# Attention loop of a transformer layer: a second accumulator bank for one head of the pair, and the epilogue's copies reordered

**Profile.** How to read it: one execution, slowest core, us unless ns; L and a number is a source line. 1 busy time by engine, 2 the same in 40 slices (tenths; PEclk the granted TensorE clock), 3 DMA queues, 4 the chain that set the end, 5 groups by cost and what they waited for, 6 DMA issues and landing times. The chain is left out here.

```text
span 4957.4 us, 42107 instructions; the slowest of 8 cores (4895.5 to 4957.4 us)
## 1 busy us (share of the span) xinstructions
PE 2963.7 (60%) x12366; PEld 1064.6 (21%) x12366; DVE 2078.2 (42%) x3552; ACT 1798.5 (36%) x2139; POOL 67.6 (1%) x110
## 2 busy tenths in 40 slices
PE   0000287888876322487887884224885988277577
PEld 0000133212111111232221211111332333033233
DVE  1443333344545344342454454443444444343433
ACT  0000232867765121235776762221221222232322
POOL 0001000000000000000000000000000000100000
PEclk9999987779888655698888886556997999588788
DMA  7665200000000122100000000213111011423231
GB/s 218 229 236 200 67 26 13 1 5 3 3 5 3 62 67 75 56 33 1 3 3 5 3 3 29 77 62 117 51 47 64 39 48 50 140 85 119 85 119 64
DMA packets 152902, 311.66 MB, mean 63 GB/s; under 512 B 65445, under 2 KB 98277, under 8 KB 148582
## 3 DMA queue, kind: packets, MB, share of 16 engines
q1 hardware_dynamic: 134570, 218.76, 13.6%
q0 software_dynamic: 18112, 90.22, 5.2%
HBM read 206.16 MB, written 98.60 MB: 61 GB/s over the span
## 5 line engine op out<-in xcount | busy, mean ns | idle before, releaser
L675 ACT ACTIVATE ptil<-sc,negM 128x1024 bf16<-128x1024 f32 x1024 | 1057.1, 1138 | 376.8 <-PE sc L614 376.1
L683 PE MATMUL accA<-ptil,vres 128*65 128x512 bf16 x1024 | 461.0, 450 | 155.5 <-DVE tmpB L700 154.6
L611 PE MATMUL sc<-qres,kres 64*128 64x512 bf16 x1024 | 431.1, 421 | 43.4 <-ACT ptil L675 4.5
L614 PE MATMUL sc<-qres,kres 64*128 64x512 bf16 x1024 | 440.7, 431 | 0.0
L685 PE MATMUL accB<-ptil,vres 128*65 128x512 bf16 x1024 | 439.9, 430 | 0.0
L1148 PE MATMUL p2a<-w2q,ring 128*128 128x512 bf16 x1024 | 240.6, 399 | 182.5 <-DVE outt L1165 157.3
L693 DVE COPY lbufA<-accA 1x512 f32<-1x512 f32 x64 | 43.8, 685 | 623.3 <-PE accB L685 619.1
L837 PE MATMUL pw<-ident,xqtm 128*128 128x128 bf16 x256 | 32.4, 306 | 413.9 <-DVE xqtm L828 413.9
L974 ACT ACTIVATE hsb<-pcA,convb_s 128x512 bf16<-128x512 f32 x128 | 87.9, 687 | 524.3 <-PE pcA L965 486.4
L941 PE MATMUL pwA<-xqd,w1q 128*128 128x512 bf16 x1024 | 244.8, 382 | 45.0 <-DVE hsc L950 45.0
L159 ACT ACTIVATE stat<-stat 128x1 f32<-128x1 f32 x128 | 26.0, 203 | 667.7 <-DVE stat L154 667.6
(11 more groups left out here) (203 smaller groups left out, 4338.3 us busy)
## 6 DMA issues: line engine op xcount, KB each, us to landing
hs_sp<-hsb SPq DMA_DIRECT2D x64, 512.0 KB, 2.6
ring<-hs_sp SPq DMA_DIRECT2D x8, 4096.0 KB, 16.1
wstg<-w1t SPq DMA_DIRECT2D x8, 2048.0 KB, 9.4
wstg<-w1t POOLq DMA_DIRECT2D x8, 2048.0 KB, 11.8
wstg<-w2t SPq DMA_DIRECT2D x8, 2048.0 KB, 11.5
wstg<-w2t POOLq DMA_DIRECT2D x8, 2048.0 KB, 13.9
xra<-x SPq DMA_DIRECT2D x32, 512.0 KB, 3.9
xrb<-x SPq DMA_DIRECT2D x32, 512.0 KB, 5.3
```

The lines of the kernel that those rows point to most:

```text
L611: TE.matmul(sc[sl][:, 0:512], kc_[0:64, kt * 128:(kt + 1) * 128], qc_[0:64, qc * 512:(qc + 1) * 512], start=True, stop=True, tile_position ...
L614: smmv[g] = st.inc(TE.matmul(sc[sl][:, 512:1024], kc_[64:128, kt * 128:(kt + 1) * 128], qc_[64:128, qc * 512:(qc + 1) * 512], start=True, ...
L675: expv[pl] = ss.inc(S.activation(ptil[pl][:], sc[sl][:], AF.Exp, bias=negM[:, p:p + 1], scale=1.0))
L683: TE.matmul(accA[:], dc4[:, kt, 0:65], ptil[pl][:, 0:512], start=(kt == 0), stop=(kt == NKT - 1))
```

**Timings so far.**

| what | value |
|---|---|
| time, median of 3 runs | 4941.87 us (4939.41 to 5014.85) |
| profiled execution | 4958.99 us |
| its span, slowest core | 4957.4 us (cores: 4895.5 to 4957.4) |
| mean granted TensorE clock, that core | 0.827 of full speed |
| PE busy | 2963.7 us (60%) |
| DVE busy | 2078.2 us (42%) |
| ACT busy | 1798.5 us (36%) |
| first and last Exp of the attention loop | 867.7 and 3012.6 us |

**Task.**

```python
x = x + layernorm(attn(layernorm(x)))        # x: (16, 2048, 1024), 16 heads of 64
x = x + layernorm(ffn(layernorm(x)))         # bit-linear 1024 -> 4096, conv, silu, bit-linear back

def attn(h):
    q, k, v = heads(h @ wq + bq), heads(h @ wk), heads(h @ wv + bv)
    q, k = apply_rope(q, k, cos, sin)
    attn = softmax((q @ k.T) / sqrt(64))      # per head, 2048 x 2048
    return merge(attn @ v) @ wo + bo
```

**Patch.** A fifth PSUM tensor of accumulators, `accA2`, is added; head A's chunks alternate between `accA` and `accA2`, and the first accumulation of a chunk into one of them waits for the epilogue of two chunks ago. Head B keeps its one bank. In the epilogue the two copies that empty `accB` come first and release it on their own; the two of head A follow. The accumulation of head A and that of head B now have a wait each.

```diff
+                accA2 = _ph.enter_context(nc.psum_tensor(_un("accA2"), [65, 512], F32))
...
+                    epivA = [0, 0]
+                    epivB = 0
...
+                        accAd = accA if qc % 2 == 0 else accA2
                         if kt == 0:
-                            sv.wait(TE, epiv)
-                        TE.matmul(accA[:], dc4[:, kt, 0:65], ptil[pl][:, 0:512],
+                            sv.wait(TE, epivA[qc % 2])
+                        TE.matmul(accAd[:], dc4[:, kt, 0:65], ptil[pl][:, 0:512],
                                   start=(kt == 0), stop=(kt == NKT - 1))
+                        if kt == 0:
+                            sv.wait(TE, epivB)
                         avv3[pl] = st.inc(TE.matmul(
                             accB[:], dc4[:, kt, 65:130], ptil[pl][:, 512:1024],
                             start=(kt == 0), stop=(kt == NKT - 1)))
...
-                            V.tensor_copy(lbufA[0:1, qc * 512:(qc + 1) * 512],
-                                          accA[64:65, :])
-                            sv.inc(V.tensor_copy(lbufB[0:1, qc * 512:(qc + 1) * 512],
-                                                 accB[64:65, :]))
-                            V.tensor_copy(
-                                attA[0:64, p * T + qc * 512:p * T + (qc + 1) * 512],
-                                accA[0:64, :])
-                            epiv = sv.inc(V.tensor_copy(
+                            V.tensor_copy(lbufB[0:1, qc * 512:(qc + 1) * 512],
+                                          accB[64:65, :])
+                            epivB = sv.inc(V.tensor_copy(
                                 tmpB[p % 2][:, qc * 512:(qc + 1) * 512],
                                 accB[0:64, :]))
+                            V.tensor_copy(lbufA[0:1, qc * 512:(qc + 1) * 512],
+                                          accAd[64:65, :])
+                            epivA[qc % 2] = epiv = sv.inc(V.tensor_copy(
+                                attA[0:64, p * T + qc * 512:p * T + (qc + 1) * 512],
+                                accAd[0:64, :]))
```

**After the run.** Run time went down by 3.4%.

The changed kernel takes 4775.54 us (median of 9 runs) where the kernel before takes 4945.05 us (10 runs): a ratio of 0.9659, 95% interval 0.9636 to 0.9681, so 169.5 us less. The medians are of all runs, while the ratios and their intervals leave out the runs in which one die's cores took longer at a lower granted clock. The profiled execution has a span of 4768.7 us on the slowest core, and the cores now lie between 4750.8 and 4768.7 us; before they lay between 4895.5 and 4957.4.

The account below looks back on a forecast made before the run. ScalarE's Exp limits the attention loop at the full clock, and its idle time at 64 stops sets the end. Shorter stops, 96 us, plus the clock, 25 us, sum to 121 us less: 4821 us, range 4770 to 4860.

Parts of the forecast that it names:

- ScalarE's idle time sets the end: In the attention loop, ScalarE's 1.98 us standing still at each of 64 chunk stops sets the end, not TensorE's idle time.
- The first term: At 64 chunk starts, accB starts 1.5 us sooner and ScalarE's idle time falls from 1.98 to about 0.5 us: about 96 us.
- The second term: After epilogues, the shorter stop spares half of them the 0.8 us ScalarE loses to a lower clock: another 25 us.
- The feared other side: A remaining TensorE stop of about 1 us drops the clock at 32 more epilogues: 4872 us; within 2% had chance 0.23.

**Why the prediction was right, and its term for the clock too small.**

The main cause: at each of 62 chunk starts the loop stood still until four copies had emptied both accumulators, and it now stands still for two copies only. This pays twice. ScalarE's own stop shrinks from about 2.1 us to 0.63 us, and TensorE's shorter stop (0.93 us where it was 2.5) no longer drops its clock. Of the 169.5 us gained, some 74 us are the clock: with the stop left as long as it was and 8 unused matmuls put into it, the kernel took 4868.9 us where the kernel before took 4943.1, and on six of eight cores the clock stayed at 1.00 after 62 of 64 epilogues. The other 93 us, from 4868.9 to 4775.5, are the shorter stop itself. The attention loop alone gives the same shares with less scatter: by the median of the eight cores it took 1418.7 us before, 1342.2 with the long stop filled and 1252.7 changed, so 76 us for the clock and 90 for the stop.

- **That ScalarE's idle time sets the end was right.** The forecast said that Exp limits the loop at the full clock, and that what counts is how long ScalarE stands still. On the slowest core of each trace its idle time in front of Exp fell by 167.4 us, and the loop's time by 179.8; the other 12.4 us are Exp's own busy time.
- **The first term, the stop from 1.98 to about 0.5 us at 64 chunk starts, 96 us, was right.** The changed trace shows 0.63 us, at 62 starts, as the first chunk of a sequence has nothing to wait for. Between the two kernels whose clock stayed up (the long stop filled, and the changed kernel), ScalarE's idle time at the chunk and loop starts falls from 135.5 to 46.2 us, by 89.3, and the measured time by 93.3. A part of the missing 0.13 us is that two copies now end 1.38 us after the first has begun, where half of the four copies was put at 1.30.
- **The second term, 25 us for the clock, was a third of what it measured, 74 to 76 us.** The forecast was that the change spares half the epilogues a loss of 0.8 us, and both factors were too small. The clock is below 0.95 after 50 of 64 epilogues on the slowest core of the trace before and after 36 to 48 on the others, and the change spares not half of them but all, except the last of each sequence, behind which the loop ends. And 0.8 us is the loss behind one mild fall: there ScalarE ran back to back again after two waits, 3 us behind the stop. Compared with the same chunk of the kernel whose stop was filled, that chunk took 1.1 us longer, and the 48 chunks with a fall at their start on that core 1.9 us on average. Where the clock was still low as a pair's output was scaled, that stop was longer as well: 166.4 us in all fell to 152.7. The measured 4775.5 us lies in the range of 4770 to 4860 close to its lower end for this reason: the first term held, and the second was too small.
- **The feared other side, that a stop of about 1 us still lets the clock fall, did not come.** The changed kernel's stop is 0.93 us on TensorE, and the clock was at 1.00 after 62 of 64 epilogues. With the rest of the stop filled as well the kernel took 4771.3 us, against 4775.5 without, inside the scatter.
- **Neither part of the change does it alone.** With the second bank but both copies of head A first, the kernel took 4994.4 us; with the new order but one bank, 4981.9 us; both are slower than the 4943.1 us of the kernel before. `accA`'s matmul stands ahead of `accB`'s in TensorE's queue, so `accA` must be free at once and `accB` early, or the stop is as long as ever.

The Trainium skill, page "TensorE: Matmul & The Clock Gate", Part 1, says that the low clock is the default state and that activity releases it. This case's runs agree: with 8 matmuls of no use in each stop the clock stayed at 1.00 where it had fallen, and the time was 74.2 us less. The same page, section "Loop structure matters more than you think", has a loop in which a copy out of PSUM doesn't cool the engine, with the next tile's matmuls following immediately. In the kernel before they could not follow, for the next tile needed the bank that was being copied, and the clock fell after 50 of 64 epilogues; in the changed kernel they follow but for 0.93 us, and the clock stayed up.

What stays open: why the two half changes lose 51 and 39 us. In the loop alone they lose 35 and 46 us. With the new order and one bank, some 12 us are the longer series of copies (0.19 us, 62 times). The clock was down after 57 epilogues in place of 50 on the slowest cores; how much of the rest that is, and why it fell more often, was not settled. The length of TensorE's stop alone does not explain it: with the second bank and head A's copies first it was shorter than before, 2.32 us against 2.47.

**What to carry to other kernels.**

Where TensorE waits for an accumulator to be emptied, price the wait twice: once as the idle time of the engine that limits the loop, and once as the lower clock after it, read from the granted clock in windows behind every such stop and not behind one. To release accumulators early, follow TensorE's queue: the bank whose matmul comes first must be free at once, and the copies that release the next one must come first in the epilogue. A quick test of what the clock costs is to fill the stop with matmuls that nobody uses, into a PSUM bank that is free just then.

**What the runs showed of the hardware that was not expected.**

- The same stop kept the clock up or let it fall by whether TensorE worked in it: idle for about 2.5 us, the clock fell after 50 of 64 epilogues; with 1.90 us of matmuls in the same stop and 0.64 us idle behind them it stayed at 1.00 after 62, and so it did with 0.93 us idle. The length of one idle stretch does not decide alone: on the slowest core before, the stops behind which the clock stayed up (2.47 to 2.54 us) were as long as most of those behind which it fell (2.47 to 2.89).
- Four copies of unchanged size took 2.60 us in the order A, B, A, B, with starts 0.61, 0.71 and 0.61 us apart, and 2.79 us in the order A, A, B, B, with starts 0.70, 0.71 and 0.70 us apart. What goes with it is not the accumulator but the rows read: a copy followed after 0.61 us where it read the same rows as the one ahead of it (row 64 after row 64, rows 0 to 63 after rows 0 to 63), and after 0.70 or 0.71 us where they changed, from the same accumulator or the other. Two copies of equal shape out of `pib`, rows 0 to 63 and then rows 64 to 127, are 0.70 us apart as well. No run changed the rows alone. The copies before between the two that the earlier trace rows shows, and the two out of `pib`:

```profile
1203.80 0.68 DVE L695 COPY lbufB<-accB 1x512 f32<-1x512 f32 x1
1204.51 0.68 DVE L697 CAST attA<-accA 64x512 bf16<-64x512 f32 x1
...
1179.08 0.68 DVE L645 CAST invbA<-pib 64x512 bf16<-64x512 f32 x1 [5.97 <-PE pib L640]
1179.78 0.69 DVE L647 CAST invbB<-pib 64x512 bf16<-64x512 f32 x1
```

- The loop's time differed between cores that do the same work, from 1401.6 to 1433.9 us, with the clock under 0.95 after 36 to 50 epilogues; in the changed kernel, with 2 on each core, it was 1251.8 to 1256.5. The spread of the whole kernel says less: it was 61.9 us in the trace before and 17.9 us in the changed one, but 19 to 61 us in seven other runs before and 19 to 43 us in seven other runs of the changed kernel.
- A granted clock between 0.50 and 1.00 is not always a mixture of the two levels: with the 8 unused matmuls in the stop it stood at 0.81 on core 7 through seven windows in a row, of which this is one. What set it was not tested.

```profile
964.00:968.00 4.00, 3.65 (x15) 0.88 (x14) 4.00 (x4) 2.00 (x2) 0.00 (x0) 0.81 0.00 0
```
